# Spectral matrices with frequency innermost, their product rows on every eighth partition, and the hats' transfers on ScalarE's queue

## What was changed

The destination of each of the sixteen matrix loads, and of the eight hat loads, changes from 16 neighbouring partitions to every eighth partition, so that the rows of a slot stay together in both operands. The store of the hats and their loads are issued by ScalarE and no longer by SyncE behind the matrix loads. `gf` holds column by column with the frequency innermost: the copies from PSUM write in the order in which they read, the application reads runs of four frequencies from each column, and the copy of its result turns the order back. (In `results`, `C` is 128 and `QUAD` is 4.)

```diff
@@ -675,16 +675,8 @@
             sp.dma_start(dft[:], dram["dft"]).then_inc(dft_in, 16)
             for odd in range(2):
                 for s in range(SLOTS):
-                    sp.dma_start(mat[K_F * s:K_F * (s + 1), odd].rearrange("k (q e) d -> k q (e d)", q=SLOTS),
+                    sp.dma_start(mat[s:128:SLOTS, odd].rearrange("k (q e) d -> k q (e d)", q=SLOTS),
                                  dram["mat_parts"][:, :, MAT_PART[s], odd].rearrange("q k c -> k q c")).then_inc(mat_in[odd], 16)
-
-            sp.wait_ge(hats_cut, 3)
-            sp.dma_start(dram["hat_parts"], hpart[:]).then_inc(hats_stored, 16)
-            sp.wait_ge(hats_stored, 16)
-            parts = dram["hat_parts"].rearrange("(g r) h f -> h r g f", r=RG)
-            for s in range(SLOTS):
-                sp.dma_start(sp_["hats"][K_F * s:K_F * (s + 1)].rearrange("k a (h f) -> k (a h) f", h=2), parts[HAT_PART[s], 0:K_F]).then_inc(hats_in, 16)
-            sp.wait_ge(hats_in, 16 * SLOTS)
 
         @block.gpsimd
         def _(pool):
@@ -734,16 +726,23 @@
                 else:
                     act.wait_ge(hat_taken, 1)
                 act.activation(hpart[:, part], hat[:], ACT.Copy).then_inc(hats_cut, 1)
+            act.wait_ge(hats_cut, 3)
+            act.dma_start(dram["hat_parts"], hpart[:]).then_inc(hats_stored, 16)
             for n in range(2 * B):
                 k, odd = divmod(n, 2)
                 act.wait_ge(turn_ok, n + 1)
                 act.activation(ut[:, k, odd].rearrange("p i c -> p (i c)"), turned[n][0:PT, :], ACT.Copy).then_inc(turn_taken, 1)
 
+            act.wait_ge(hats_stored, 16)
+            parts = dram["hat_parts"].rearrange("(g r) h f -> h r g f", r=RG)
+            for s in range(SLOTS):
+                act.dma_start(sp_["hats"][s:128:SLOTS].rearrange("k a (h f) -> k (a h) f", h=2), parts[HAT_PART[s], 0:K_F]).then_inc(hats_in, 16)
             for k in range(B):
                 for p in range(2):
                     act.wait_ge(fwd_ok, 4 * k + 2 * p + 1)
                     act.activation(columns(k, p, 0, 0), bank(k, p, 0), ACT.Copy)
                     act.activation(columns(k, p, 1, 1), bank(k, p, 0), ACT.Copy).then_inc(re_ok, 1)
+            act.wait_ge(hats_in, 16 * SLOTS)
 
         @block.vector
         def _(dve):
@@ -870,6 +869,10 @@
                         out.append((y, quads, ri, slice(h * 512 // parts, (h + 1) * 512 // parts), GB * (len(out) + 1)))
             return out
 
+        def by_column(odd, nf):
+
+            return gf[odd].rearrange("p f e -> p (f e)")[:, 0:2 * nf * C].rearrange("p (e f) -> p e f", f=2 * nf)
+
         def in_place(n):
 
             first = sum(CHUNK_QUADS[:n])
@@ -943,7 +946,7 @@
                 n, odd = divmod(s, 2)
                 nf = QUAD * CHUNK_QUADS[n]
                 table = uc[:, n % 2].rearrange("c q (t s) -> c q t s", t=2)
-                matrices = gf[odd].rearrange("p f e -> p (f e)")
+                matrices = by_column(odd, nf)
                 first, last = columns.start == 0, quads == 1 or columns.stop == 512
                 if y == 0 and ri == 0 and first:
                     pe.wait_ge(g_act, (s + 1) * (NQ // 2))
@@ -957,9 +960,11 @@
                     pe.wait_ge(y_dve if y % 2 else y_act, copies(before, y))
                 for g in range(GROUPS):
                     quad = GROUPS * y + (0 if quads == 1 else g)
-                    f = ri * nf + QUAD * quad + (g if quads == 1 else 0)
+                    f = ri * nf + QUAD * quad
+                    own = slice(f + g, f + g + 1) if quads == 1 else slice(f, f + QUAD)
+                    wide = own.stop - own.start
                     mm = pe.matmul(yp[RG * g:RG * (g + 1), y, columns], table[:, quad, ri, YR // 2 * odd:YR // 2 * odd + YR],
-                                   matrices[:, f * C + columns.start:f * C + columns.stop],
+                                   matrices[:, columns.start // wide:columns.stop // wide, own],
                                    start=(odd == 0 and ri == 0), stop=(odd == 1 and ri == 1 and last))
                 if ri == 1 and last:
                     if (y, quads) == banks_of(n)[-1]:
@@ -989,7 +994,7 @@
                     if s >= 2:
                         eng.wait_ge(applied, s - 1)
                 eng.wait_ge(g_made, s * NQ + q + 1)
-                out = gf[odd][:, 0:2 * nf, q * EQ:(q + 1) * EQ].rearrange("p f e -> p e f")
+                out = by_column(odd, nf)[:, q * EQ:(q + 1) * EQ]
                 copy(out, gp[:, q % GB, 0:EQ * 2 * nf].rearrange("p (e f) -> p e f", e=EQ)).then_inc(g_taken, 1)
 
             def results(n, y, quads):
@@ -1003,8 +1008,9 @@
                     eng.wait_ge(applied, 2 * n + 2)
                 else:
                     eng.wait_ge(y_made, sum(len(banks_of(i)) - 1 for i in range(n)) + y + 1)
-                used = C if quads == 1 else 512
-                copy((yc_last if last else yc)[:, y, 0:used], yp[:, y, 0:used]).then_inc(y_taken, 1)
+                wide = 1 if quads == 1 else QUAD
+                to, of = (t[:, y, 0:wide * C] for t in (yc_last if last else yc, yp))
+                copy(to.rearrange("p (f e) -> p f e", f=wide), of.rearrange("p (e f) -> p f e", f=wide)).then_inc(y_taken, 1)
 
             for q in range(mine, NQ, 2):
                 matrices(0, q)
```

## The program it belongs to

```python
def _stu_conv(phi, u, n):
    Vf = jnp.fft.rfft(phi, n=n, axis=0)
    Uf_p = jnp.fft.rfft(u, n=n, axis=1)
    Uf_m = jnp.fft.rfft(u * sgn3, n=n, axis=1)
    U_plus = jnp.fft.irfft(Vf[None, :, :, None] * Uf_p[:, :, None, :], n=n, axis=1)[:, :sl]
    U_minus = jnp.fft.irfft(Vf[None, :, :, None] * Uf_m[:, :, None, :], n=n, axis=1)[:, :sl]
    U_minus = U_minus * sgn[None, :, None, None]
    return (U_plus, U_minus)

def _compute_spectral(u, sigma, phi, Mpp, Mpm):
    U_plus, U_minus = _stu_conv(phi, u, PADDED_SL)
    s = sigma ** SIGMA_POW
    out = jnp.einsum('btkd,k,kde->bte', U_plus, s, Mpp)
    out = out + jnp.einsum('btkd,k,kde->bte', U_minus, s, Mpm)
    return out
```

## Baseline

| what | value |
| --- | --- |
| time, median of 3 runs | 1227.31 us (1224.17 to 1230.49) |
| profiled execution, its own time | 1224.62 us |
| span of its slowest core | 1222.8 us |
| busy: PE, DVE, ACT | 1103.3 us (90%), 981.5 us (80%), 962.6 us (79%) |
| loads of `mat`, 16 of 512.0 KB, issue to landing | 45.7 us, median |
| copies to `gf`: DVE 256, ACT 256 | 95.9 + 96.4 us, 95.7 + 96.8 us |
| `bm_gp` products | 124.5 us busy |
| most that the DMA moved in one of 40 slices | 341 GB/s (337 in two others, expert weights) |

### One profiled run, no edit

The page is one execution under the profiler, slowest core; times in us unless marked ns, Lnnn a source line. Parts: engine busy times, 40 slices in busy tenths (PEclk is TensorE's granted clock), DMA queues, the critical chain, the costliest instruction groups (busy, mean ns, idle before and its releaser), DMA issues. The chain is left out here.

```text
span 1222.8 us, 28039 instructions; the slowest of 8 cores (1207.3 to 1222.8 us)
## 1 busy us (share of the span) xinstructions
PE 1103.3 (90%) x12641; PEld 621.9 (51%) x12641; DVE 981.5 (80%) x1106; ACT 962.6 (79%) x840; POOL 17.5 (1%) x118
## 2 busy tenths in 40 slices
PE   7998889999999989999989999950999999989996
PEld 5454457566444645545645445620555555546652
DVE  5999999999999999999999997520898989913221
ACT  5999989999999999999999998310899999910120
POOL 1000000000000000000000000000000000100010
PEclk8999989999999999999999999975999999989998
DMA  6000004000003000003000000998301111259976
GB/s 161 2 22 21 2 1 96 2 2 2 2 1 96 2 2 2 1 2 96 2 2 2 1 2 27 163 132 109 120 28 30 31 30 31 64 132 337 341 241 215
DMA packets 27137, 78.01 MB, mean 64 GB/s; under 512 B 4094, under 2 KB 13248, under 8 KB 24920
## 3 DMA queue, kind: packets, MB, share of 16 engines
q1 hardware_dynamic: 26282, 75.01, 24.1%
q0 software_dynamic: 448, 0.80, 0.3%
q10 hardware_dynamic: 288, 0.40, 0.1%
HBM read 66.75 MB, written 9.44 MB: 62 GB/s over the span
## 5 line engine op out<-in xcount | busy, mean ns | idle before, releaser
L628 PE MATMUL a_acc<-a_diff,a_selectors 128*32 128x378 f32 (+3 forms) x8448 | 688.7, 481 | 43.4 <-ACT a_diff L407 22.5
L407 ACT ACTIVATE a_diff<-a_z,a_neg 128x1512 f32<-128x1512 f32 (+2 forms) x496 | 715.7, 1535 | 14.8 <-PE a_acc L628 8.2
L628 PEld LDWEIGHTS a_acc<-a_diff,a_selectors 128*32 128x32 f32 x8448 | 381.7, 110 | 347.8 <-issue 167.5
L540 DVE TENSOR_SCALAR a_diff<-a_z,a_w 128x1458 f32<-128x1458 f32 (+2 forms) x464 | 429.8, 989 | 6.9 <-PE a_acc L628 6.3
L552 DVE SCALAR_TENSOR_TENSOR a_diff<-a_z,a_w,a_diff 128x1512 f32<-128x1512 f32 x96 | 170.4, 1788 | 0.7
L934 PE MATMUL bm_gp<-h_hats,k_mat 128*128 128x96 bf16 (+1 forms) x2048 | 124.5, 208 | 50.0 <-PEq L640 46.4
L934 PEld LDWEIGHTS bm_gp<-h_hats,k_mat 128*128 128x128 bf16 x2048 | 96.0, 97 | 133.2 <-issue 47.9
L1024 ACT ACTIVATE bm_gf<-bm_gp 128x384 f32<-128x384 f32 (+1 forms) x128 | 95.7, 876 | 57.5 <-PE bm_gp L934 56.3
L993 DVE COPY bm_gf<-bm_gp 128x384 f32<-128x384 f32 (+1 forms) x128 | 95.9, 845 | 54.0 <-PE bm_gp L934 52.5
L993 DVE COPY h_gf<-bm_gp 128x384 f32<-128x384 f32 (+1 forms) x128 | 96.4, 846 | 10.6 <-PE bm_gp L934 9.4
L1024 ACT ACTIVATE h_gf<-bm_gp 128x384 f32<-128x384 f32 (+1 forms) x128 | 96.8, 881 | 6.6 <-PE bm_gp L934 5.4
(11 more groups left out here) (224 smaller groups left out, 473.1 us busy)
## 6 DMA issues: line engine op xcount, KB each, us to landing
k_w1a<-in_w SPq DMA_DIRECT2D x10, 2048.0 KB, 21.8
a_cand<-in_mat SPq DMA_DIRECT2D x4, 2048.0 KB, 16.5
k_mat<-scratch_mat_parts SPq DMA_DIRECT2D x16, 512.0 KB, 45.7
k_mat<-in_w SPq DMA_DIRECT2D x4, 2048.0 KB, 45.7
scratch_mat_parts<-a_mpart SPq DMA_DIRECT2D x4, 768.0 KB, 6.7
scratch_utab<-h_gf SPq DMA_DIRECT2D x5, 576.0 KB, 7.2
bm_uc<-scratch_utab SPq DMA_DIRECT2D x5, 576.0 KB, 4.8
k_mat<-in_idft SPq DMA_DIRECT2D x2, 1274.0 KB
```

The lines of the kernel that those rows point to most:

```text
L407: act.activation(placed(n, g, t), image(t), ACT.Relu, bias=neg[:, t.j, t.tap, g:g + 1]).then_inc(act_tile, 1)
L540: dve.tensor_scalar(placed(n, g, t), image(t), scalar, None, ALU.max).then_inc(dve_tile, 1)
L628: mm = pe.matmul(to, selectors[:, t.j * PER_GROUP:(t.j + 1) * PER_GROUP], at, start=(n == 0), stop=(n == STEPS - 1), skip_group_check=True)
```

## A guess before measuring

It took TensorE's 46.42 us wait for matrices and hats, and strided copies that nearly fill their engines, to bound the kernel. Gains of 43 + 13 + 4 = 60 us gave 1167 us, range 1150 to 1188.

## On the chip

The edit saved 4.0% of the run time.

The changed kernel takes 1179.8 us (median) against 1228.9 us before: the ratio is 0.9595, 95% interval 0.9557 to 0.9633, which is 49.8 us of 1228.9. One of the four executions of the changed kernel took 1243.8 us at a lower granted clock on four cores, and the ratio leaves it out. The two profiled executions lie 43.9 us apart (1224.62 and 1180.68 us); before, the profiled one was among the faster ones. I follow TensorE through five points: the end of the forward transform, the first spectral product, the first application of the second set, the last applications, the start of the back transform.

The account below looks back on a forecast made before the run.

Parts of the forecast that it names:

- its sum: Whole kernel: 43 us before the products, 13 in 15 sets and about 4 in the first set, together 60 us.
- the gap goes, and by about 43 us: TensorE's 46.42 us idle between forward transform and first spectral product: products start near 814, 43 us off the critical path.
- matrices in SBUF before about 812: Matrix loads: with spread rows at least 220 GB/s instead of 133, so the 8.4 MB land before about 812.
- the hats, which were to be back before the transform ended at 810.8: Hats, cut near 783: sent on ScalarE's queue at once, they return before the transform ends at 810.8.
- 4 were forecast: First set, which has only products: about 4 us gained.
- the copies held TensorE back: Sets: copies of 384 elements fall from 835 and 867 to about 550 ns, product groups from 0.85-1.08 to about 0.79 us.
- The forecast of 0.9 us a set: 15 sets after the first: each falls from 13.47 to 12.6 us, 0.9 us a set, 13 us in all.
- The way to a slower kernel: Application's reads in runs of four: if they double its 6.3 us, sixteen sets lose 100 us, about 1267 us; slower 0.04.

## Afterwards

### Why the prediction was right, and where its sum was off

**The main cause.** The kernel became 49.8 us faster above all because TensorE no longer stands idle before its spectral products: 46.42 us have become 5.01. That idling was a transfer of 8.4 MB of matrices from DRAM to SBUF whose rows went to sixteen neighbouring partitions at 133 GB/s with all DMA engines full, and the store and loads of the hats that queued behind it. On every eighth partition it moves 215 to 242 GB/s, and the hats go beside it. With the rows moved alone the kernel gained 28.3 us, with the hats' transfers on another queue alone 10.8, with both 37.9. The new layout gained 12.5 us alone and 9 to 12 on top of the two. That the destination rows set the rate was shown with two kernels that differ only in them, and whose loads have eight rows each: 201 GB/s on every fourth partition, 61 on eight neighbours.

The Trainium skill, SBUF — State Buffer, section on the DMA port swizzle, says that bits 4 to 2 and bit 6 of the partition number pick one of 16 ports and that adding 32 changes nothing. By that rule a load of sixteen neighbours reaches 4 ports, one of every eighth partition 8, one of eight neighbours 2 and one of eight rows four apart 8, and these runs agree in order: 133, 215 to 242, 59 to 78 and 201 to 221 GB/s. The page's 27.2 GB/s for a port would give, as an estimate, 109, 218, 54 and 218; the measurements decide. That adding 32 changes nothing, no run here tests by itself, and the runs show the rates and not the ports.

**Right: the gap goes, and by about 43 us.** 41.4 were measured. The forecast had the first product at 814; it came at 816.80.

**Right in direction, wrong in its time: matrices in SBUF before about 812.** They kept landing until about 824. The step that failed is the sum of bytes: 2.5 MB of transform tables and 0.8 MB of weights for the products ahead of the transform go first on the same queue, and 0.7 MB of hats go in between, which the forecast left out beside the 8.4 MB. 12.4 MB at 224 GB/s, the mean from 780 to 815, take 55 us, and the matrix loads were issued from 768.6 on: about 824. The hats, which were to be back before the transform ended at 810.8, were back near 816.4: 10.8 us for their store and up to 16.6 for a load, while the engines were full. This cost the 2 to 3 us between 814 and 816.8.

**Missed: what an early start runs into.** No term of the sum held the stores of the table of spectra, though the program makes the second set's copies wait for them. They are issued when the products start; before, no matrices were left in front of them, and they landed in 7.2 us, hidden behind the first set. Now they landed in 12.9, the first set had become shorter (10.3 us and not 12.9 from the first product to the first application, a gain of 2.6 where 4 were forecast), and TensorE waited 6.61 us. Behind the wait the granted clock was 0.50, the lower of its two levels (1.2 GHz): three groups of products took 1.57, 1.57 and 1.39 us and not 0.91, with the applications between them about 2.7 us in all. So the first two sets became 6.7 us longer, where the forecast had them some 5 us shorter. This is the largest error of the sum. With both transfer changes and the old layout the wait for these stores was there too, 4.4 us of TensorE's time.

**Right: the copies held TensorE back.** The forecast put a contiguous copy of 384 elements at about 550 ns; it takes 552 on VectorE and 489 on ScalarE. Groups of sixteen products, which took 0.85 to 1.16 us, now all take 0.85 or 0.86. The forecast of 0.9 us a set was too high: 14 sets went from 13.51 to 12.77 us each, 0.73 us, so 10.3 us and not the 12.6 that 0.9 would give. It was worked out from one set of 13.47 us; the sets of 48 frequencies took 13.06 to 13.54 and now take 12.55 or little more, 0.8 us on average. The sets of 52 frequencies gained less, as their last applications became slower.

**The way to a slower kernel came about only in a small part.** It was that the application reads four elements and then jumps, which might double it. With runs of four it takes 605 ns before and after. With single elements, in the four left-over frequencies of a chunk of 52, it takes 428 ns and not 273; the group of 24 products that holds sixteen of them takes 2.07 us and not 1.50, which makes about 2.3 us in the four sets that have one. No term of the sum held it. The Trainium skill, SBUF — State Buffer, in the same section, has 16-byte lines in SBUF, full rate as long as several reads fall on each, and a penalty where each read goes to a new line; four float32 fill one line, and the trace agrees on both sides.

Sum as it came: 41.4 - 6.7 + 10.3 - 0.3 = 44.7 us in the two profiled executions, against 60 forecast; the medians lie 49 us apart.

### What to carry to other kernels

When a transfer keeps all DMA engines full and still moves a fraction of what another transfer of the same kernel moves, look at which partitions its rows go to before looking at its size or its queue. A contraction doesn't care in which order its rows lie, so the placement is free as long as both operands share it. When a wait is taken away, list what is queued behind the transfer that ended it: here the next consumer of the same queue took back 6.6 us. And let a PSUM eviction write in order, and give the jumps to the matmul's moving operand, as long as its runs are four float32; with runs of one it took 428 ns and not 273.

### What the runs showed that was not expected

- A load of eight rows kept about half of the DMA engines busy (share 0.52 where 1.02 with sixteen rows), and with the rows four partitions apart these moved 201 GB/s, nearly as much as all of them did with the rows on every eighth partition (215). Counted for each busy engine, an estimate from shares and rates, that is 25 GB/s against 14; rows on neighbours gave about 8, sixteen of them (133 GB/s) or eight (61). The Trainium skill, DMA: Bandwidth & Descriptors, section "Why a DMA increments its semaphore by 16 and not by 1", has the number of engines be the largest up to 16 that divides the slowest dimension of both sides; eight rows give eight, which agrees with 0.52.
- In the kernel with the rows spread by four and split loads, the granted clock was 0.81 through most of 784 to 940 us though TensorE was busy, on a program whose products are the same; it was 1.00 again from 960 on. At that clock a group of products took 0.96 us, not 0.85. It was 0.81 from 792 to 816 in the kernel with loads of eight neighbours too, which ran on the same chip, and from 792 to 800 in the one with only the rows moved, on another. On the first chip the kernel before ran at a lower mean clock as well (0.944 to 0.966, against 0.956 to 0.968), so the split loads are not shown to be the cause; it stays open.
- Small transfers on another queue aren't free of a big one: the eight hat loads of 49 KB took 2.5 us each on an empty machine, 13.5 beside the faster matrix load and 20.2 beside the slow one.
